# Scaling of x moved to ScalarE, and tiles of h shared out anew, in a quantised feed-forward

**Profile.** How to read it: one execution, slowest core, us unless ns; L and a number is a source line. 1 busy time by engine, 2 the same in 40 slices (tenths; PEclk the granted TensorE clock), 3 DMA queues, 4 the chain that set the end, 5 groups by cost and what they waited for, 6 DMA issues and landing times. The chain is left out here.

```text
span 750.1 us, 9292 instructions; the slowest of 8 cores (745.6 to 750.1 us)
## 1 busy us (share of the span) xinstructions
PE 568.5 (76%) x3351; PEld 293.8 (39%) x3356; DVE 485.4 (65%) x990; ACT 247.3 (33%) x414; POOL 253.1 (34%) x265
## 2 busy tenths in 40 slices
PE   4596988897788889898754477757647999574596
PEld 4334443544345354545233233224311323343364
DVE  2504667878668767776877588878664571553673
ACT  0202525243151515233430387751301344211020
POOL 0300416153170715243451477834100262301241
PEclk9786999899799989899785598878855999879698
DMA  6600202003020201001000471000394000000000
GB/s 207 180 34 2 67 1 85 2 1 123 0 85 1 85 1 43 16 1 57 0 1 0 102 250 32 1 0 1 76 137 40 1 1 1 1 0 0 1 0 29
DMA packets 19781, 31.28 MB, mean 42 GB/s; under 512 B 4293, under 2 KB 12942, under 8 KB 19606
## 3 DMA queue, kind: packets, MB, share of 16 engines
q1 hardware_dynamic: 19734, 30.68, 15.5%
HBM read 28.00 MB, written 2.90 MB: 41 GB/s over the span
## 5 line engine op out<-in xcount | busy, mean ns | idle before, releaser
L443 POOL TENSOR_SCALAR_AFFINE_SELECT pt<-pt 128x1024 f32<-128x1024 f32 x64 | 69.4, 1106 | 202.5 <-ACT pt L526 202.3
L526 ACT ACTIVATE pt<-psum 128x1024 f32<-128x1024 f32 x64 | 61.9, 1018 | 67.4 <-PE psum L673 67.4
L609 PE MATMUL psum<-wckv,xt 128*128 128x512 f32 x128 | 75.4, 732 | 0.8 <-ACT xt L498 0.8
L883 DVE TENSOR_REDUCE top<-psum 128x8 f32<-128x264 f32 (+1 forms) x64 | 50.2, 823 | 33.4 <-PE psum L646 33.3
L1826 POOL TENSOR_SCALAR_AFFINE_SELECT d_pt<-d_pt 128x128 f32<-128x128 f32 (+1 forms) x48 | 23.1, 487 | 88.3 <-ACT d_pt L1899 88.2
L671 PE MATMUL psum<-qt,kpad 32*128 32x512 f32 x256 | 40.8, 710 | 13.0 <-ACT pt L526 13.0
L609 PEld LDWEIGHTS psum<-wckv,xt 128*128 128x128 f32 x128 | 38.3, 316 | 26.3 <-issue 18.5
L641 PE MATMUL psum<-kpad,qt 32*128 32x258 f32 (+3 forms) x512 | 31.6, 362 | 21.3 <-DVE top L883 16.1
L2145 DVE TENSOR_REDUCE d_top<-psum 128x1 f32<-128x384 f32 (+3 forms) x44 | 27.4, 641 | 27.5 <-PE psum L1962 26.9
L1349 POOL TENSOR_TENSOR h<-up,gate 128x512 f32<-128x512 f32 x32 | 41.1, 1303 | 10.4 <-ACT up L1479 5.4
L1999 PE MATMUL psum<-d_pt,d_v 128*32 128x512 f32 (+3 forms) x128 | 43.5, 449 | 0.9 <-ACT d_nd L1856 0.5
(11 more groups left out here) (345 smaller groups left out, 1174.6 us busy)
## 6 DMA issues: line engine op xcount, KB each, us to landing
xin<-in_x SPq DMA_DIRECT2D x8, 512.0 KB, 6.2
ctx_t<-in_ctx_t SPq DMA_DIRECT2D x8, 512.0 KB, 4.7
xres<-in_x_mirrored SPq DMA_DIRECT2D x8, 512.0 KB, 3.9
parts_dram<-d_part SPq DMA_DIRECT2D x2, 768.0 KB, 7.5
d_qs<-parts_dram SPq DMA_DIRECT2D x12, 128.0 KB, 6.6
d_ks<-parts_dram SPq DMA_DIRECT2D x12, 128.0 KB, 7.2
rot<-in_rot SPq DMA_DIRECT2D x1, 1024.0 KB, 12.3
raw_weight<-in_l0f_down SPq DMA_DIRECT2D x1, 704.0 KB, 6.1
```

The costliest lines, as they stand in the source:

```text
L443: pool.affine_select(out=p, in_=p, pattern=[[0, 2], [1, S]], compare_op=ALU.is_ge, fill=0.0, base=1, channel_multiplier=-CF).then_inc(mask ...
L526: act.activation(pt[:, n % 2, 2 * i:2 * i + 2, :], quad[:, 2 * i:2 * i + 2, :], ACT.Exp, scale=D ** -0.5)\
L609: last = pe.matmul(KV[:, :], xt[:, k, i:i + CF * (NC - 1) + 1:CF], wckv[:, i, k, :], start=i == 0 and k == 0, stop=i == CF - 1 and k == KT ...
L883: last = dve.tensor_reduce(top[:, t, :, 2 * f:2 * f + 2], quad[:, :, OFF[t]:OFF[t] + 2 * nk].rearrange("p r (e k) -> p r e k", e=2), AX.X, ...
```

**Old kernel.**

| what | value |
|---|---|
| median of 3 runs | 752.28 us (750.14 to 796.84) |
| the profiled execution | 751.84 us, span 750.1 us |
| VectorE busy over the span | 485.4 us (65%) |
| TensorE busy | 568.5 us (76%) |
| ScalarE busy | 247.3 us (33%) |
| GpSimd busy | 253.1 us (34%) |
| pass for the maximum of h | 418.4 to 500.2 us |
| in 447 to 457 us: VectorE, ScalarE, GpSimd, TensorE busy | 9.05, 7.89, 8.00, 7.77 of 10 us |

**Computes.**

```python
def _act_fake_quant(x, clip_factor):
    scale = jax.nn.sigmoid(clip_factor) * jnp.max(jnp.abs(x)) / QMAX
    return jnp.clip(_ste_round(x / scale), -QMAX - 1.0, QMAX) * scale
...
# _L0_ffn_ref, x is layernormed; I = 704
xq = _act_fake_quant(x, clip_x)
h = jax.nn.silu(xq @ wq_gate.T) * (xq @ wq_up.T)
y = _act_fake_quant(h, clip_down) @ wq_down.T
```

**Patch.** ScalarE scales all four tiles of 128 tokens with one activation each, x * rq + x_shift, where x_shift = -mean * rq is made once by VectorE. Its place is after tile 2 of the turn, and at the start ahead of the first copy of `xqt`. VectorE and GpSimd scale no more. GpSimd multiplies tiles 1 and 4 (before: 0, 1, 3, 4), VectorE tiles 0, 2, 3, 5 (before: 2, 5).

```diff
@@ -53,15 +53,13 @@
 FR = [min(P, F - P * i) for i in range(FT)]
 QMAX = 127.0

-POOL_TILES = (0, 1, 3, 4)
+POOL_TILES = (1, 4)
 DVE_TILES = tuple(i for i in range(FT) if i not in POOL_TILES)
 GATES = 3

 PRODUCTS = 3

-POOL_ROWS = 2
-
-SCALE_AFTER = 1
+SCALE_AFTER = 2
 ROUND_AHEAD = 1

 ROUND_AFTER, TURN_AFTER, COPY_AFTER = 0, 4, 4
@@ -1267,10 +1265,11 @@
         sd = sb("sd", [P, D])
         level = sb("level", [P, 2, 2])
         rq = sb("rq", [P, NX])
+        x_shift = sb("x_shift", [P, NX])
         peak_all = sb("peak_all", [P, 2])
         peak_turned, level_done = sem("peak_turned"), sem("level_done")

-        setup_quantised(nc, g, sw, sd, level, rq, peak_all, peak_turned, level_done)
+        setup_quantised(nc, g, sw, sd, level, rq, x_shift, peak_all, peak_turned, level_done)

         with ExitStack() as inner:
             ctx2 = inner
@@ -1284,7 +1283,7 @@
             gate = sb("gate", [P, GATES, S])
             up = sb("up", [P, len(POOL_TILES), S])
             hmax = sb("hmax", [P, FT * B])
-            scaled, dve_scaled = sem("scaled", 2), sem("dve_scaled", TT - POOL_ROWS)
+            scaled = sem("scaled")
             rounded = sem("rounded", 2)
             turned = sem("qturned", 1)
             xqt_done = sem("xqt_done", 1)
@@ -1325,20 +1324,6 @@

             @block.gpsimd
             def _(pool):
-                def scale_x(b, first=False):
-
-
-                    if not first:
-                        pool.wait_ge(rounded.sem, rounded.at(b - 1, 2))
-                    if b == OWN:
-                        pool.wait_ge(own_rq.sem, 1)
-                    rows, tiles = xs[:, 0:POOL_ROWS, :], at(b * TT, POOL_ROWS)
-                    pool.tensor_tensor(rows, x[:, tiles, :], mean_rstd[:, tiles, 0].unsqueeze(2).broadcast_to([P, POOL_ROWS, D]),
-                                       ALU.subtract).then_inc(scaled.sem, 1)
-                    pool.wait_ge(scaled.sem, scaled.at(b, 1))
-                    pool.tensor_tensor(rows, rows, rq[:, tiles].unsqueeze(2).broadcast_to([P, POOL_ROWS, D]), ALU.mult)\
-                        .then_inc(scaled.sem, 1)
-
                 def multiply(b, n, first=False):

                     i = POOL_TILES[n]
@@ -1352,29 +1337,16 @@

                     for n in range(len(POOL_TILES)):
                         multiply(b, n, first)
-                        if n == SCALE_AFTER and b + 2 < B:
-                            scale_x(b + 2)

                 pool.memset(h[FR[-1]:P, FT - 1, :], 0.0).then_inc(h_padded.sem, 1)
                 pool.wait_ge(h_padded.sem, 1)
-                scale_x(0, first=True)
-                scale_x(1)
                 pipelined(pool, turn)

             @block.vector
             def _(dve):
                 def round_x(b):

-                    if b:
-                        dve.wait_ge(rounded.sem, rounded.at(b - 1, 2))
-                    if b == OWN:
-                        dve.wait_ge(own_rq.sem, 1)
-                    for t in range(POOL_ROWS, TT):
-                        n = b * TT + t
-                        dve.tensor_scalar(xs[:, t, :], x[:, n, :], mean_rstd[:, n, 0:1], rq[:, n:n + 1], ALU.subtract, ALU.mult)\
-                           .then_inc(dve_scaled.sem, 1)
-                    dve.wait_ge(dve_scaled.sem, dve_scaled.at(b + 1, 0))
-                    dve.wait_ge(scaled.sem, scaled.at(b, 2))
+                    dve.wait_ge(scaled.sem, scaled.at(b, 1))
                     dve.tensor_scalar(xs[:, :, :], xs[:, :, :], ROUND, ROUND + QMAX, ALU.add, ALU.min).then_inc(rounded.sem, 1)
                     dve.wait_ge(rounded.sem, rounded.at(b, 1))

@@ -1387,6 +1359,8 @@
                     n = FR[i]
                     dve.wait_ge(up_done.sem, up_done.at(b, i + 1))
                     dve.wait_ge(silu_done.sem, silu_done.at(b, i + 1))
+                    if b:
+                        dve.wait_ge(hmax_done.sem, hmax_done.at(b - 1, i + 1))
                     dve.scalar_tensor_tensor(h[0:n, i, :], pb[3 + 2 * (i % PRODUCTS)][0:n, :], sw[0:n, 1, i:i + 1],
                                              gate[0:n, i % GATES, :], ALU.mult, ALU.mult).then_inc(dve_h.sem, 1)

@@ -1402,6 +1376,9 @@
                         dve.wait_ge(own_read.sem, 16 * 2)
                         dve.tensor_scalar(rq[:, own_tiles], mean_rstd[:, own_tiles, 1], level[:, 0, 1:2], None, ALU.mult)\
                            .then_inc(own_rq.sem, 1)
+                        dve.wait_ge(own_rq.sem, 1)
+                        dve.scalar_tensor_tensor(x_shift[:, own_tiles], mean_rstd[:, own_tiles, 0], -1.0, rq[:, own_tiles],
+                                                 ALU.mult, ALU.mult).then_inc(own_rq.sem, 1)
                     for i in range(FT):
                         if i in DVE_TILES:
                             multiply(b, i)
@@ -1456,6 +1433,17 @@

             @block.scalar
             def _(act):
+                def scale_x(b):
+
+                    if b:
+                        act.wait_ge(rounded.sem, rounded.at(b - 1, 2))
+                    if b == OWN:
+                        act.wait_ge(own_rq.sem, 2)
+                    for t in range(TT):
+                        n = b * TT + t
+                        last = act.activation(xs[:, t, :], x[:, n, :], ACT.Identity, bias=x_shift[:, n:n + 1], scale=rq[:, n:n + 1])
+                    last.then_inc(scaled.sem, 1)
+
                 def copy_xqt(b):

                     act.wait_ge(turned.sem, turned.at(b, 1))
@@ -1478,10 +1466,14 @@
                                 act.wait_ge(pool_h.sem, pool_h.at(b - 1, POOL_TILES.index(i) + 1))
                             act.activation(up[0:n, POOL_TILES.index(i), :], pb[3 + 2 * (i % PRODUCTS)][0:n, :], ACT.Copy,
                                            scale=sw[0:n, 1, i:i + 1]).then_inc(up_copied.sem, 1)
+                        if i == SCALE_AFTER and b + 2 < B:
+                            scale_x(b + 2)
                         if i == COPY_AFTER and not last:
                             copy_xqt(b + 1)

                 act.activation(gate[:, 0, 0:1], ones[:, 0:1], ACT.Silu)
+                scale_x(0)
+                scale_x(1)
                 copy_xqt(0)
                 pipelined(act, turn)

@@ -1575,7 +1567,7 @@
     dve.wait_ge(level_done.sem, 3 * n + 3)


-def setup_quantised(nc, g, sw, sd, level, rq, peak_all, peak_turned, level_done):
+def setup_quantised(nc, g, sw, sd, level, rq, x_shift, peak_all, peak_turned, level_done):

     ident, ones, pb, mean_rstd = (g[k] for k in ("ident", "ones", "banks", "mean_rstd"))
     with ExitStack() as ctx:
@@ -1588,7 +1580,7 @@
         w_scale = g["w_scale"]
         diag = sb("diag", [P, KT, P])
         diag_done = sem("diag_done")
-        sd_done = sem("sd_done")
+        sd_done, rq_done = sem("sd_done"), sem("rq_done")
         block = ctx.enter_context(nc.Block())

         @block.vector
@@ -1599,7 +1591,9 @@

             dve.tensor_scalar(sw[:, :, :], w_scale[:, 0:2, :], level[:, 0, 0:1], None, ALU.mult)
             others = at(0, OWN * TT)
-            dve.tensor_scalar(rq[:, others], mean_rstd[:, others, 1], level[:, 0, 1:2], None, ALU.mult)
+            dve.tensor_scalar(rq[:, others], mean_rstd[:, others, 1], level[:, 0, 1:2], None, ALU.mult).then_inc(rq_done, 1)
+            dve.wait_ge(rq_done, 1)
+            dve.scalar_tensor_tensor(x_shift[:, others], mean_rstd[:, others, 0], -1.0, rq[:, others], ALU.mult, ALU.mult)
             dve.wait_ge(sd_done, 1)
             dve.tensor_copy(sd[:, :], pb[6][:, 0:D])
```

**Estimate beforehand.** The prediction took a loop between VectorE and ScalarE through the single xs to bound batches 1 to 5: 5.5 us more there, 1.5 to 2 at the start, 1.3 less at the end, about +6, so 758 us (751 to 762).

**After the run.** Slower: a run takes 1.1% more time than it did.

The kernel takes 759.32 us (758.33 to 760.09, 4 runs) against 751.78 us before (4 runs, one more than in the table above); the ratio is 1.0107, with a 95% interval of 1.0084 to 1.013. That is about 8 us slower. Executions in which the cores of a die ran at a lower clock are left out of every ratio here, so a ratio can say less than the median of all runs beside it.

A forecast was written before the change was run, and what follows sets the result against it.

The forecast's parts named there:

- A loop forms and bounds the batches: In each batch, VectorE's rounding frees xs, ScalarE scales and makes gates, VectorE multiplies and rounds; each engine waits in turn.
- The loop's length: Batches 1 to 5: 10.15 us each, 1.1 us more than 9.05, 5.5 us in all; VectorE's part 4.55 us.
- The start: Start of the pass: both first scalings stand ahead of ScalarE's first copy of xqt, costing about 1.5 to 2 us.
- The last two batches: End of the pass: nothing is scaled there, so VectorE's shorter list saves about 1.3 us.
- The sum: Whole kernel: longer batches, costlier start and saving at the end give about +6 us, hence 758 us.
- VectorE's own share: VectorE per batch: minus 1.69 us scaling, plus 1.32 us multiplications, 7.7 us of work; alone saves about 1.3 us.

**Why the prediction was right, and where its terms were off.**

The kernel is about 8 us slower than before (759.32 against 751.78 us), and the main cause is a loop through one buffer. ScalarE scales x into a single buffer, in the middle of its list, and so waits there for VectorE's rounding; all that ScalarE still owes the batch, up to the gate of tile 5, comes after that, and VectorE can't reach its next rounding without it. VectorE and ScalarE take turns in place of working side by side. This is shown twice: with two buffers for the scaled x, and nothing else altered, the changed kernel falls from 759.3 to 745.6 us (batch 10.8 to 8.0 us); with one buffer and the scaling put at the end of ScalarE's turn it takes 749.07 us. The second cause is GpSimd, whose multiplication holds up VectorE's rounding inside that loop: with the multiplication cut to one column the kernel takes 755.96 us.

- **A loop forms and bounds the batches: right.** Forecast was a loop through both engines that makes five batches longer. In the changed kernel a turn shows the chain, with 1.36 us of idle ScalarE ahead of the scaling and 1.52 us of idle VectorE ahead of tile 3, and VectorE busy for 7.8 of 10 us where it had 9.0.
- **The loop's length: sized too short.** Forecast 10.15 us per batch, 4.55 us for VectorE's part; measured 10.83, with 5.45 us for that part in a typical turn. The missing term is GpSimd, of which the prediction said that it no longer holds VectorE up: it multiplies tile 1 while VectorE rounds, and a rounding that takes 0.69 us alone takes 1.64. With tile 1 cut to one column on GpSimd the roundings were all at 0.69 us, VectorE's part was 4.51 us, the batch 9.90 us and the kernel 755.96 us. So five batches cost 9.1 us and not 5.5. Without the hold-up they cost 4.9 us by the trace, so it makes about 4.3 us there; the kernel's time fell by 3.4 us. ScalarE's part was as forecast, 5.4 us, with four scalings in 2.07 us. The lower clock of TensorE in this stretch (0.83 against 1.00 in the cut kernel) changed neither ScalarE's part (5.41 and 5.39 us) nor the 2.4 us from tile 5 to the next tile 0. The Trainium skill, SBUF — State Buffer, section "Who interferes with whom", says that a `tensor_scalar` of VectorE can enter a mode that takes a port pair shared with GpSimd, and that the second to issue "fully blocks". The trace agrees: in the changed kernel GpSimd's multiplication ends at 463.41, the rounding beside it at 463.95, 0.54 us later, with most of its 0.69 us still to do; the maxima beside the same multiplications keep their 0.67 us.
- **The start: right in size, in part by luck.** Forecast 1.5 to 2 us, as two scalings stand ahead of the first copy of the turned x; measured 1.7 us. The copy does come 1.2 us later. But with the scaling at the end of ScalarE's turn it comes just as late, and tile 5 of the first batch only 0.3 us later than before: 1.4 of the 1.7 us go with the scaling of batch 2 in the middle of batch 0's turn, which the forecast counted from batch 1 on only.
- **The last two batches: sized too small.** Forecast 1.3 us saved where nothing is scaled, though the same prediction put the saving at 1.3 us for each batch; measured 2.6 us, 2.3 of them in batch 6. Batch 6 alone had taken 10.3 us before, where its two scalings and two roundings took 1.97, 0.69 and 1.63 us, and takes 8.0 now.
- **The sum.** +6 us forecast, +8.2 us by the trace of the pass (1.7 + 9.1 - 2.6), 7.5 us by the profiled spans: the loop was short by 3.6 us, the end by 1.3 us the other way. That the forecast of 758 us came within 1.3 us of the measured 759.32 owes something to these two misses pulling apart.
- **VectorE's own share: the step was wrong, but the sum didn't suffer.** The prediction took 1.69 us as what scaling two tiles costs VectorE. The change takes the scaling away altogether, so the sum needed no more than that; but read as work, it hides that the division of tiles has a merit of its own. With the new division alone (VectorE and GpSimd still scaling) the kernel takes 744.3 us, 7 us less than before, where 753.5 us were expected by that reading: the same two instructions take 0.72 us when GpSimd is at rest. 1.69 us was mostly waiting. With the scaling on ScalarE alone and the old tiles it takes 762.3 us, about 10 us more than before. So one half of the change gains 7 us and the other loses more than twice that on top of it, from 744.3 to 759.3.

Before the change the single buffer was filled from two sides: GpSimd scaled its two tiles early, VectorE its own two only just ahead of the rounding. A milder form of the loop can be read there: GpSimd waits 1.69 us for the rounding, scales for 2.1 us, and VectorE then idles 0.34 and 0.54 us behind its multiplications.

What stays open: that this milder loop is what the new division of tiles relieves is read from the trace and not tested apart from the shorter scaling. How much of the 2.6 us at the end is a matter of GpSimd's timing alone, no run separates either.

**What to carry to other kernels.**

Before moving a producer to another engine, ask which buffer it fills and who frees it, and draw the loop over one turn: what the receiving engine still owes after its wait, and what the freeing engine needs of that. Work that fits by busy time (here 7.6 us of ScalarE in 9 us) says nothing on it; a second buffer, or a place in the list at which the buffer is long free, opens the loop. When one instruction has two durations in a trace (0.40 and 1.20 us for one scaling), treat the longer as a wait and find out behind whom, before counting it as work that a move would save.

**What the runs showed of the hardware.**

- A VectorE `tensor_scalar` from SBUF to SBUF is held up while GpSimd runs a `tensor_tensor`: 128x1024 took 0.69 us alone and up to 1.69 us beside it, two of 128x256 took 0.72 us alone and 1.69 us beside it, 2.35 us at most. VectorE's multiplication with one operand in PSUM (0.74 us) and its maximum (0.67 us) kept their time throughout. GpSimd is held up too: its multiplication took 1.27 us alone and 1.85 us where it began 0.05 us ahead of a rounding and ran beside two. There the first rounding kept its 0.67 us, though by the recorded starts it came second; so starts 0.05 us apart don't tell who is held up.
- ScalarE takes 0.49 us from start to start for 128x256 from SBUF with scale and bias per partition (four in 2.07 us, eight in 4.02 us), and 0.57 us for 128x512 from PSUM: four tiles of half the length cost nearly as much as four whole ones. The Trainium skill, ScalarE: Activation LUTs, section "What ACT_TABLE_LOAD costs", gives 186 ns plus 0.833 ns per element for an activation, and about 93 ns more for each pointer operand. For 256 elements with two such operands that is an estimate of 585 ns; the trace agrees, with a median of 585 ns for one scaling.
